# A non-local block: squares moved by query block, and g loaded ahead of them

**Profile.** The page is one execution under the profiler, slowest core; times in us unless marked ns, Lnnn a source line. Parts: engine busy times, 40 slices in busy tenths (PEclk is TensorE's granted clock), DMA queues, the critical chain, the costliest instruction groups (busy, mean ns, idle before and its releaser), DMA issues.

```text
span 1605.8 us, 22893 instructions
## 1 busy us (share of the span) xinstructions
PE 1341.6 (84%) x7632; PEld 1264.3 (79%) x7632; DVE 1032.1 (64%) x2239; ACT 902.7 (56%) x2024; POOL 873.9 (54%) x691
## 2 busy tenths in 40 slices
PE   7699958899589995899958998589985899858886
PEld 7689857898588985789857998589985899857785
DVE  5667755677466774567746767377683766937673
ACT  3456644566446664466645665366663666636564
POOL 2566545665456664466635765457554665544334
PEclk9899988999899997999979999799997999979998
DMA  4463553536444463444634455344644465344534
GB/s 121 92 177 102 124 130 81 158 99 147 107 103 137 105 151 99 121 118 108 162 95 119 109 134 142 99 109 125 150 112 103 107 156 142 89 103 105 132 79 109
DMA packets 128787, 191.00 MB, mean 119 GB/s; under 512 B 16800, under 2 KB 79520, under 8 KB 128672
## 3 DMA queue, kind: packets, MB, share of 16 engines
q1 hardware_dynamic: 83936, 113.55, 26.9%
q10 hardware_dynamic: 44736, 75.98, 19.7%
HBM read 47.91 MB, written 28.31 MB: 47 GB/s over the span
## 4 chain that ended last, share of the span: by engine, by line
PE 32%; DVE 27%; DMA 12%; POOL 11%; SPq 6%; ACT 5%; issue 5%; ACTq 3%; POOLq 0%; DVEq 0%
DVE quads L786 11%; DMA prob<-quads 8%; DVE prob L757 8%; SPq L278 5%; POOL pt_lo L409 5%; PE ps_s L435 5%; PE ps_s L437 5%; PE ps_s L436 5%; PE ps_s L443 4%; PE ps_y L435 4%; DMA g_lo<-g_rows 3%; PE ps_y L436 3%; PE ps_y L437 3%; ACTq L657 3%; DVE pt_lo L779 3%
## 5 line engine op out<-in xcount | busy, mean ns | idle before, releaser
L409 POOL TENSOR_TENSOR pt_lo<-prob,pt_hi 128x512 fp32r<-128x512 f32 x432 | 555.5, 1290 | 472.3 <-ACT pt_hi L707 472.3
L757 DVE TENSOR_SCALAR_CACHE_REDUCE prob<-ps_s 128x768 f32<-128x768 f32 x432 | 405.6, 944 | 222.6 <-PE ps_s L437 133.2
L435 PE MATMUL ps_y<-pt_hi,g_hi 128*128 128x384 f32 x864 | 340.9, 395 | 183.0 <-POOL pt_lo L409 146.9
L631 ACT ACTIVATE prob<-prob,neg_max 128x768 f32<-128x768 f32 x432 | 404.9, 937 | 8.6 <-DVE neg_max L763 7.1
L707 ACT ACTIVATE pt_hi<-prob 128x512 fp32r<-128x512 f32 x432 | 272.8, 632 | 229.1 <-DVE quads L786 114.3
L703 ACT ACTIVATE pt_hi<-ps_t 128x256 fp32r<-128x256 f32 x432 | 165.8, 384 | 401.3 <-PE ps_t L558 301.3
L435 PE MATMUL ps_s<-phi_hi,th_hi 128*128 128x384 f32 x864 | 305.5, 354 | 47.2 <-DVE prob L757 41.6
L435 PEld LDWEIGHTS ps_y<-pt_hi,g_hi 128*128 128x128 f32 x864 | 168.5, 195 | 205.8 <-issue 176.2
L437 PE MATMUL ps_y<-pt_hi,g_lo 128*128 128x384 f32 x864 | 302.0, 350 | 0.0
L436 PE MATMUL ps_y<-pt_lo,g_hi 128*128 128x384 f32 x864 | 301.9, 349 | 0.0
L437 PE MATMUL ps_s<-phi_hi,th_lo 128*128 128x384 f32 x864 | 296.4, 343 | 0.0
(11 more groups left out here) (88 smaller groups left out, 1431.2 us busy)
## 6 DMA issues: line engine op xcount, KB each, us to landing
prob<-quads SPq DMA_DIRECT2D x384, 144.0 KB, 4.6
prob<-quads ACTq DMA_DIRECT2D x384, 144.0 KB, 4.5
xc<-x SPq DMA_DIRECT2D x48, 384.0 KB, 5.6
res<-x SPq DMA_DIRECT2D x48, 384.0 KB, 6.0
out<-res ACTq DMA_DIRECT2D x47, 384.0 KB, 5.8
g_rows<-wf SPq DMA_DIRECT2D x48, 192.0 KB, 4.9
g_lo<-g_rows SPq DMA_DIRECT2D x48, 192.0 KB, 3.1
out<-res ACTq DMA_DIRECT2D x2, 192.0 KB, 1.9
```

The costliest lines, as they stand in the source:

```text
L409: nc.gpsimd.tensor_tensor(ring_moved(pt_lo, k), moved_pair(s, k), ring_moved(pt_hi, k).bitcast(F32), ALU.subtract).then_inc(lo0_ready, 1)
L435: nc.tensor.matmul(dst, w_pair[0], x_pair[0], start=begin, stop=False)
L631: nc.scalar.activation(prob[:, s % 2, q, cols], prob[:, s % 2, q, cols], ACT.Exp, bias=neg_max[:, s % 2, q:q + 1], accum_out=part_sum[:, s ...
L757: nc.vector.tensor_scalar(prob[:, s % 2, q, part * 2 * UNIT:(part + 1) * 2 * UNIT].rearrange("p (u c) -> p u c", u=2), ps_s[:, at:at + 2, ...
```

**Timings so far.**

| | before |
|---|---|
| median of 3 runs | 1613.18 us (1610.81 to 1617.3) |
| the profiled execution, its own time | 1607.62 us |
| its span in the profile | 1605.8 us |
| PE / PEld busy | 1341.6 us (84%) / 1264.3 us (79%) |
| DVE / ACT / POOL busy | 1032.1 (64%) / 902.7 (56%) / 873.9 us (54%) |
| mean granted TensorE clock | 0.945 |
| chain that ended last | PE 32%, DVE 27%, DMA 12%, POOL 11%, SPq 6%, ACT 5% |
| moves, issue to landing | 4.6 us (SPq), 4.5 us (ACTq), 144 KB each |

**Reference program.**

```python
def _L0_conv_ref(x, w1, b1, w2, b2, w3, b3, w4, b4):
    x_theta = conv1x1(x, w1, b1)
    x_phi = conv1x1(x, w2, b2)
    x_g = conv1x1(x, w3, b3)
    x_g = x_g.reshape(B, -1, C_MID)
    x_theta = x_theta.reshape(B, -1, C_MID)
    x_phi = x_phi.reshape(B, C_MID, -1)
    att = jnp.einsum('bnc,bcm->bnm', x_theta, x_phi)
    att = jax.nn.softmax(att, axis=-1)
    y = jnp.einsum('bnm,bmc->bnc', att, x_g)
    y = y.reshape(B, C_MID, H, W)
    x_last = conv1x1(y, w4, b4)
    return x + x_last
```

**Modification.** The moves of SyncE are split by query block `q`: 16 transfers for the first block, which wait only for its own three turned spans, then 8 for the second block, which wait for all six. ScalarE's 8 transfers carry only the second block. So a step has 32 transfers of half the size in place of 16. The second part of g is loaded before the moves of step 5 instead of after them, and the splits of g move to later ticks: from ticks 8, 10, 14, 16 of step 5 and 2, 4 of step 0 to tick 17 of step 5 and ticks 2, 5, 8, 11, 14 of step 0. The ticks at which the loads may start (`G_AT`) stay.

```diff
+    SPLIT_G_AT = [BLOCKS + LAG - 2 + GPART * (part - 1) for part in range(GPARTS)]
-    MOVES = QUADS * QUADS
+    MOVES = MOVED * QUADS * QUADS
...
-            def move_squares(steps_before, s):
-                sp.wait_ge(span_turned, MOVED * PARTS * (steps_before + 1))
+            def move_squares(steps_before, s, q):
+                sp.wait_ge(span_turned, MOVED * PARTS * steps_before + (q + 1) * PARTS)
                 for r in range(QUADS):
-                    for b in range(QUADS // 2):
-                        sp.dma_start(prob[b * QUAD:(b + 1) * QUAD, s % 2, 0:MOVED, r * BLOCKS * QUAD:(r + 1) * BLOCKS * QUAD],
-                                     quads[r * QUAD:(r + 1) * QUAD, :, b, :, :].rearrange("p q t a -> p q (t a)")
+                    for b in range(QUADS if q == 0 else QUADS // 2):
+                        sp.dma_start(prob[b * QUAD:(b + 1) * QUAD, s % 2, q, r * BLOCKS * QUAD:(r + 1) * BLOCKS * QUAD],
+                                     quads[r * QUAD:(r + 1) * QUAD, q, b, :, :].rearrange("p t a -> p (t a)")
                                      ).then_inc(block_moved, 16)
...
                 if s == STEPS - 1 and not last:
                     load_g(n + 1, 0)
+                    load_g(n + 1, 1)
                 if has_next(s, last):
-                    move_squares(STEPS * n + s + 1, (s + 1) % STEPS)
+                    for q in range(MOVED):
+                        move_squares(STEPS * n + s + 1, (s + 1) % STEPS, q)
                 load_res(n, s, row)
-                if s == STEPS - 1 and not last:
-                    load_g(n + 1, 1)
...
-                    if s == STEPS - 1 and not last and t in G_AT:
-                        split_g(n + 1, G_AT.index(t))
-                    if s == 0 and not first and t + BLOCKS in G_AT:
-                        split_g(n, G_AT.index(t + BLOCKS))
+                    if s == STEPS - 1 and not last and t in SPLIT_G_AT:
+                        split_g(n + 1, SPLIT_G_AT.index(t))
+                    if s == 0 and not first and t + BLOCKS in SPLIT_G_AT:
+                        split_g(n, SPLIT_G_AT.index(t + BLOCKS))
...
-                act.dma_start(prob[b * QUAD:(b + 1) * QUAD, s % 2, 0:MOVED, r * BLOCKS * QUAD:(r + 1) * BLOCKS * QUAD],
-                              quads[r * QUAD:(r + 1) * QUAD, :, b, :, :].rearrange("p q t a -> p q (t a)")
+                act.dma_start(prob[b * QUAD:(b + 1) * QUAD, s % 2, MOVED - 1, r * BLOCKS * QUAD:(r + 1) * BLOCKS * QUAD],
+                              quads[r * QUAD:(r + 1) * QUAD, MOVED - 1, b, :, :].rearrange("p t a -> p (t a)")
                               ).then_inc(block_moved, 16)
```

More of the change, by code:

```diff
@@ L82, in nonlocal_block @@
     assert len(unit_tick) == STEP_UNITS and max(unit_tick) < T_PROJ and max(EXP_AT) < BLOCKS and T_PROJ + 3 * 2 <= BLOCKS and SPLIT_STEP < STEPS - 1 and len(EXP_AT) == GROUP * PARTS
-    assert G_AT[-1] < 2 * BLOCKS
+    SPLIT_G_AT = [BLOCKS + LAG - 2 + GPART * (part - 1) for part in range(GPARTS)]
+    assert G_AT[-1] < 2 * BLOCKS and all(a < b for a, b in zip(G_AT, SPLIT_G_AT[:2]))
     SPAN = BLOCKS // PARTS
@@ L320, in _ @@
                 load_g(0, part, first=True)
-            move_squares(0, 0)
+            for q in range(MOVED):
+                move_squares(0, 0, q)
             def step(n, s, first=False, last=False):
```

**Outcome.** Run time went down by 9.6%.

| | before | after |
|---|---|---|
| median | 1614.53 us (4 runs) | 1458.58 us (1457.64 to 1463.08, 4 runs) |
| ratio to before | | 0.9041, 95% interval 0.9014 to 0.9068 |
| span of the profiled execution | 1605.8 us | 1457.3 us |
| PE busy | 1341.6 us (84%) | 1317.4 us (90%) |
| mean granted TensorE clock | 0.945 | 0.982 |

The kernel is 9.6% faster, 156 us; the forecast of 1516 us (1475 to 1562) had the direction right and the size too small.

The account below looks back on a forecast made before the run. The prediction took the order of transfers on SyncE's queue, not saturated engines, as the bound where the change acts. From 1613 us it took 91 us at the boundaries and 6 us elsewhere: 1516 us, 1475 to 1562 in 8 cases of 10.

Parts of the forecast that it names:

- The mechanism at the image boundary: Image boundary: g's second load goes out behind SyncE's moves, GpSimd idles 13.77 us at its split; most of this should go.
- 13 us a boundary: Step across an image boundary: falls from 46.2 to 33 us, 13 us times 7 boundaries, 91 us.
- Late moves: Image boundary: early start lost, 24 SyncE issues take 14.4 us against 9.3, end some 5 us later; ScalarE waits.
- The slow clock: TensorE behind the boundary stall: mean granted clock 0.69 against 1.00 before it; most of the slow stretch should go.
- 6 us for the moves outside the boundary: Other 40 steps: 5.8 us earlier start nearly eaten by 14.4 us of issues; 0.1 to 0.2 us a step gained.
- The other side: SyncE's issues of half the bytes still take 1.32 us: about 36 us a step, 1730 us; chance of slower 0.04.

**Why the prediction was wrong in size.**

**The mechanism at the image boundary was right, its size was not.** The forecast said that GpSimd stands idle at the split of the second part of g, because SyncE issues that load behind its moves, and that the change takes this away. It does: GpSimd's waits for g fell from 164.0 us to 4.1 us. The main cause of the measured outcome is that the splits of g now come at ticks where the loads have long landed. Moving only the splits to the later ticks took the kernel from 1612 to 1499 us; with the load moved ahead as well it took 1500 us, and with the load order alone 1583 us, because the wait then moves to the next part (12.63 us at one boundary), whose load is still behind the moves. So the later splits are 113 of the 156 us; most of the rest comes from the finer, earlier moves (41 us). The forecast had set the two halves of the g change side by side. The load order adds nothing once the splits are late; the distance between load and split is what counts.

**The failed term: 13 us a boundary.** The forecast took off the one wait of 13.8 us, for the second part of g, and held back some of it for moves that would end about 5 us late. The interval across a boundary fell by 18.0 us, from 45.9 to 28.0 us, in sum 126 us against 91. What was mis-sized is the wait: the second part of g is one of several for which GpSimd stood idle. At one boundary of the kernel before it waited for the first, second, fourth, fifth and sixth part (in brackets the us):

```profile
815.73 1.02 POOL L385 TENSOR_TENSOR g_hi<-g_lo,ones 128x384 fp32r<-128x384 f32 x1 [0.72 <-DMA g_lo<-g_rows]
832.82 0.99 POOL L385 TENSOR_TENSOR g_hi<-g_lo,ones 128x384 fp32r<-128x384 f32 x1 [13.77 <-DMA g_lo<-g_rows]
843.09 1.01 POOL L385 TENSOR_TENSOR g_hi<-g_lo,ones 128x384 fp32r<-128x384 f32 x1 [2.49 <-DMA g_lo<-g_rows]
852.82 1.03 POOL L385 TENSOR_TENSOR g_hi<-g_lo,ones 128x384 fp32r<-128x384 f32 x1 [5.20 <-DMA g_lo<-g_rows]
857.09 1.02 POOL L385 TENSOR_TENSOR g_hi<-g_lo,ones 128x384 fp32r<-128x384 f32 x1 [0.89 <-DMA g_lo<-g_rows]
```

The first four of them, 22.2 us, lie in the interval of the boundary, and the later splits removed them (moved alone, they left 0.7 us a boundary at the second part). In all, 160 us of such waits stood at the seven boundaries, 95 us of them for the second part. The yardstick says the same: before, the interval right behind the boundary, which like it has no projections, took 27.2 to 28.1 us. The boundary stood 18 us above that, and all of it went. The forecast compared it with the usual step of 30.5 us.

**Late moves: the fact was right, and it costs something.** The forecast put the end of SyncE's issues some 5 us later at a boundary. At one boundary the 24 issues ran from 751.76 to 767.8 us; over the seven boundaries they end 13.7 to 14.7 us behind the last turn, against about 9.2 us before. ScalarE waited 7.75 us at tick 1. Most of that is hidden: TensorE has scores of the next step to compute and was busy for 18.53 of 20 us there, with a clock of 1.00. Not all is: behind it TensorE waited 4.0 us for `y_t`, the finished sums of the step before that ScalarE copies, 3.9 to 4.8 us at each boundary, where it had waited 1.9 to 2.8 us with the old moves and the g changes. So at the boundary the new moves gain nothing: with the old moves and the g changes the seven intervals take 194.3 us, with the new ones 195.8 us. In the last image, where the early start holds, intervals without projections fell from 28.5 to 29.5 us with the old moves to about 25.2 us.

**The slow clock had no term of its own.** The forecast said that most of the slow stretch would go and gave it no us. Behind the stall TensorE's granted clock was 0.69 at one boundary before, between its two levels of 1.2 and 2.4 GHz; after, in the 27 us behind ScalarE's wait at one boundary, it was 0.94. How much of the gain is the clock's was not separated from the wait's.

**The second failed term: 6 us for the moves outside the boundary.** The forecast set SyncE's 24 issues of 0.6 us against a head start of 5.8 us and called it nearly even. On SyncE's queue that was near the truth: the issues ended about 9.2 us behind the last turn before, and now take 15.1 to 17.0 us but begin three turns sooner and end 8.9 to 11.3 us behind it. The measured gain was 38.5 us outside the boundary and the interval behind it. What the forecast left out is what the issues cost on the other queue, ScalarE's. ScalarE computes and issues in one order, and its issues fell from a median of 0.93 to 0.53 us each; its waits at the rounding of the third block put down to "issue" (no releaser shows in the profile) fell from 74.1 to 12.6 us:

```profile
ACT pt_hi L703 <- issue: 74.1, 78, 7.7
```

```profile
ACT pt_hi L704 <- issue: 12.6, 37, 1.3
```

The moves alone, with g as before, took 1555 us, 57 us less than the kernel before; on top of the g changes they are worth 41 us (1500 to 1459 us). How the 41 us divide between ScalarE's relief and the quicker landing (2.1 against 4.6 us) was not separated. The head start is the condition for either: without it the kernel took 1633 us, 175 us more than with it, as ScalarE's waits for the moves grew from 119.2 to 329.2 us. Smaller transfers without it, shared equally between the two queues, took 1493 us, 7 us better than the large ones and barely clear of the scatter; there ScalarE had twice the issues, and they took back 59 of the 85 us by which its wait for the moves shrank.

**Given back.** The interval behind the boundary, from step 0 to step 1, grew from 193.7 to 209.4 us over seven images: four splits of 2 us each now stand between GpSimd's low halves in step 0. With the new moves and the old splits the interval takes mostly 25.1 us, with the late splits 29.9. The forecast had no term for it.

**The other side.** The forecast's strongest way to a slower kernel was that an issue of half the bytes would still take 1.32 us. It took 0.59 us in the median.

**What to carry to other kernels.**

Where an engine works strictly in its program's order, a wait in it stops all that stands behind it: put a consumer of a load several ticks behind the landing, before reordering the loads. When work is split into more transfers, count the issues on each queue against the moment from which they may start, and keep them off an engine that also computes: the same finer moves, 24 issues of them on SyncE, were worth 41 us with a start three turns earlier, and cost 133 us against the old moves without it (1633 against 1500 us). When a forecast removes a wait, add up every wait of that kind in the stretch, not the longest alone: here it was 22.2 us, not 13.8. And a wait that a forecast sees costs only the time in which TensorE has nothing to do: 4.0 us behind ScalarE's 7.75 here.

**What the runs showed of the hardware.**

An issue's time depends on what stands ahead of it, not on its bytes alone. Of the eight 144 KB moves that SyncE issued in a row, the first took 0.59 us and landed after 2.5 us; the fourth to the eighth took 1.3 to 1.4 us and landed after 4.6 to 5.4 us (medians by place in the row, kernel before). The 72 KB moves took 0.51 us at the first place and 0.59 to 0.60 us at every other of 24, and landed after 2.0 to 2.3 us (kernel after).

Issues on ScalarE hold up its computing. At its roundings it stood 110.5 us behind "issue" with 8 issues of 144 KB a step (89.8 and 20.7), 14.7 us with 8 of 72 KB (12.6 and 2.1), and 286.8 us with 16 of 72 KB (199.4 and 87.4). Of the last figure some 117 us are no price of the issues but the wait for the turned squares, an estimate from the 117.3 us that the first of these kernels shows for it under VectorE's name.
